# A graph attention stage with VectorE's and TensorE's work in each group put in another order, and its throwaway products left out

## What was changed

On TensorE the seventh sum (slot 6) moves behind the spread of the keys' second slot, the spread of the bounds and the fall of the node come ahead of the eighth sum, the differences come ahead of the last key product, and the six throwaway products are left out. On VectorE the second key product comes ahead of the weighing, the weighing of the last two pairs comes later, there are other additions around the scans, and the first key product of the group after next comes ahead of the scan across.

```diff
@@ on_tensor
                 sums_of(pe, j, h, range(2, 4))
                 if later:
                     turn_hot(pe, *later)
-                sums_of(pe, j, h, range(4, 7))
+                sums_of(pe, j, h, range(4, 6))
                 if more:
-                    keep_busy(pe, *more, 2, 6)
                     turn_scores(pe, *more)
                 if later:
                     places = places_of(*later)
...
                     row_of_ends(pe, *more)
                 if later:
                     key_of(pe, *later, 0, 1, places)
+                sums_of(pe, j, h, range(6, 7))
+                if more:
+                    spread_bounds(pe, *more)
+                    fall_of_node(pe, *more)
                 sums_of(pe, j, h, range(7, 8))
                 if later:
                     key_of(pe, *later, 1, 0, places)
                 if more:
-                    spread_bounds(pe, *more)
-                    fall_of_node(pe, *more)
+                    differences(pe, *more)
                 if later:
                     key_of(pe, *later, 1, 1, places)
-                if more:
-                    differences(pe, *more)
@@ on_vector
                 lower_sums(dve, c, j, h, places[0])
-                weigh_values(dve, j, h, 0)
-                c.wait()
                 if more:
                     multiply_keys(dve, *more, 1)
+                weigh_values(dve, j, h, 0)
                 weigh_values(dve, j, h, 1)
-                weigh_values(dve, j, h, 2)
+                c.wait()
                 add(dve, j, h, 0, places)
                 if more:
                     multiply_keys(dve, *more, 2)
-                weigh_values(dve, j, h, 3)
+                weigh_values(dve, j, h, 2)
                 add(dve, j, h, 1, places)
+                if more:
+                    multiply_keys(dve, *more, 3)
                 add(dve, j, h, 2, places)
                 if more:
-                    multiply_keys(dve, *more, 3)
                     sum_scores(dve, *more)
                 add(dve, j, h, 3, places)
-                add(dve, j, h, 4, places)
+                weigh_values(dve, j, h, 3)
                 if more:
                     scan_within(dve, *more)
+                add(dve, j, h, 4, places)
                 add(dve, j, h, 5, places)
                 if more:
                     join_slots(dve, c, *more)
                 add(dve, j, h, 6, places)
+                if later:
+                    multiply_keys(dve, *later, 0)
                 if more:
                     scan_across(dve, c, *more)
                 add(dve, j, h, 7, places)
-                if later:
-                    multiply_keys(dve, *later, 0)
```

## What the kernel has to compute

```python
q = (x @ Wq + bq).reshape(n, HEADS, DIM_OUT)
k = (x @ Wk + bk).reshape(n, HEADS, DIM_OUT)
v = (x @ Wv + bv).reshape(n, HEADS, DIM_OUT)
scores = jnp.einsum('ehd,ehd->eh', q[src], k[dst]) / jnp.sqrt(jnp.asarray(DIM_OUT, dtype=x.dtype))
m = jax.ops.segment_max(scores, dst, num_segments=n)
e = jnp.exp(scores - m[dst])
z = jax.ops.segment_sum(e, dst, num_segments=n)
p = e / jnp.maximum(z[dst], 1e-16)
out = jax.ops.segment_sum(v[src] * p[:, :, None], dst, num_segments=n)
```

## Where the time went without the edit

| | before |
|---|---|
| time, median of 3 | 7983.25 us (7977.16 to 7983.65) |
| the profiled execution's own time | 7990.19 us |
| its span | 7988.0 us |
| VectorE busy over the span | 5223.2 us (65%) |
| TensorE busy over the span | 6241.3 us (78%) |
| first attention: loop, roughly | 500 us to 2100 us of the span |
| throwaway products, this stage and the second attention | x1090, 306.4 us, mean 379 ns |

### Profiler output for the unedited kernel

How to read it: one execution, slowest core, us unless ns; L and a number is a source line. 1 busy time by engine, 2 the same in 40 slices (tenths; PEclk the granted TensorE clock), 3 DMA queues, 4 the chain that set the end, 5 groups by cost and what they waited for, 6 DMA issues and landing times. The chain is left out here.

```text
span 7988.0 us, 83414 instructions
## 1 busy us (share of the span) xinstructions
PE 6241.3 (78%) x23966; PEld 3641.9 (46%) x23966; DVE 5223.2 (65%) x11418; ACT 1233.0 (15%) x2942; POOL 4525.9 (57%) x4616
## 2 busy tenths in 40 slices
PE   1379999999657777788888799988888767777773
PEld 1136666666433333344444444433333345555552
DVE  8788999999966666544444444444444477777777
ACT  0022222222200000000000055400000032222221
POOL 1005555555367777777777611177777546666660
PEclk9999999999866566688889799955656689999997
DMA  0156666666633333354444544433333444444453
GB/s 8 62 206 176 177 179 177 179 178 178 169 113 97 96 97 97 100 126 133 135 131 132 126 158 168 156 105 101 103 101 102 108 143 114 117 117 113 114 112 98
DMA packets 451659, 1018.41 MB, mean 127 GB/s; under 512 B 122952, under 2 KB 212486, under 8 KB 444573
## 3 DMA queue, kind: packets, MB, share of 16 engines
q0 software_dynamic: 240960, 702.53, 32.8%
q1 hardware_dynamic: 210269, 310.65, 11.9%
HBM read 851.98 MB, written 160.61 MB: 127 GB/s over the span
## 5 line engine op out<-in xcount | busy, mean ns | idle before, releaser
L809 PE MATMUL psum<-rows,oh 128*128 128x257 f32 (+1 forms) x5280 | 2417.0, 572 | 672.2 <-DMA rows<-h_tab,src_i 202.4
L809 PEld LDWEIGHTS psum<-rows,oh 128*128 128x128 f32 x5280 | 1167.8, 262 | 1871.2 <-issue 1085.1
L732 POOL DMA_INDIRECT rows<-qv_tab,src_i x880 | 840.3, 955 | 1210.2 <-SPq L2746 547.1
L818 DVE TENSOR_TENSOR acc<-acc,psum 128x257 f32 (+1 forms) x1760 | 741.5, 421 | 1111.3 <-PE psum L809 984.1
L1301 POOL DMA_INDIRECT rows<-xh_tab,src_i x880 | 866.7, 985 | 581.7 <-PE psum L1381 270.6
L751 POOL DMA_INDIRECT rows<-h_tab,src_i x880 | 914.4, 1039 | 291.2 <-issue 245.5
L751 POOL DMA_INDIRECT rows<-hw_tab,rel_i x880 | 873.0, 992 | 283.7 <-issue 267.8
L751 POOL DMA_INDIRECT rows<-h_tab,wts x880 | 867.7, 986 | 268.1 <-issue 250.7
L818 DVE TENSOR_TENSOR kh<-kh,psum 128x257 f32 x880 | 370.8, 421 | 634.4 <-PE psum L809 599.8
L1381 PE MATMUL psum<-rows,oh 128*128 128x272 f32 x1760 | 603.2, 461 | 197.3 <-issue 196.0
L936 PE MATMUL psum<-kh,oht 128*128 x1760 | 530.8, 404 | 30.4 <-DVE rows L1101 23.3
(11 more groups left out here) (413 smaller groups left out, 8533.1 us busy)
## 6 DMA issues: line engine op xcount, KB each, us to landing
wts<-hots SPq DMA_DIRECT2D x220, 256.0 KB
hw_tab<-acc SPq DMA_DIRECT2D x50, 1024.0 KB, 4.1
rows<-part_tab SPq DMA_DIRECT2D x50, 512.0 KB, 5.6
hots<-oh SPq DMA_DIRECT2D x74, 256.0 KB, 2.7
rows<-qv_tab,src_i POOLq DMA_INDIRECT x880, 3.7
rows<-h_tab,src_i POOLq DMA_INDIRECT x880, 2.8
rows<-h_tab,wts POOLq DMA_INDIRECT x880, 2.8
rows<-hw_tab,rel_i POOLq DMA_INDIRECT x880, 2.8
```

The costliest lines, as they stand in the source:

```text
L732: nc.gpsimd.indirect_dma_start(rows[:, b, 0:width], None, table, bass.IndirectOffsetOnAxis(index, 0)).then_inc(ring[b], 16)
L809: mm = nc.tensor.matmul(slot_bank(n, plan), oh[:, n % RING // GROUP, n % GROUP], row, start=True, stop=True)
L818: nc.vector.tensor_tensor(to, to, slot_bank(n, plan), ALU.add).then_inc(acc_done, 1)
```

## Expected

VectorE was taken to set the stage's pace. Minus 0.75 us a group for two waits and plus about 0.85 for a new one gave plus 0.1, roughly 10 us: 7,990 us, 8 times in 10 between 7,925 and 8,065.

## Timing with the edit

The edit cost 2.4% of the run time.

The changed kernel takes 8176.71 us (median of 8 runs, 8158.94 to 8184.83), the kernel before beside it 7978.63 us (8 runs). The ratio is 1.0245, 95% interval 1.0234 to 1.0256: 2.4% slower, some 198 us. The profiled execution has a span of 8161.4 us, against 7988.0 before.

A forecast was written before the change was run, and what follows sets the result against it.

The forecast's parts named there:

- no change: Whole kernel: the likeliest case, 7,990 us; chance 0.28 of within 0.2%, 0.36 of faster, 0.36 of slower.
- dropping them frees nothing: TensorE's throwaway products: they lie in time spent waiting for the score sums, so leaving them out gains no time.
- strongest way to be slower: TensorE without throwaway products: granted clock dips as in the second attention, 0.92; 0.5 us more a group gives 8,045 us.
- Two waits gone: VectorE before the scan across and the slot join: both waits vanish, minus 0.75 us a group, 83 us in all.
- A new wait of 0.85 us before the second key product: VectorE after lowering the sums: TensorE's last key product comes about 1.5 us after the scan's end, 0.65 us covered.
- The order's sum: First attention's groups: waits removed and the new wait add up to plus 0.1 us a group, roughly 10 us.

## Looking back

### Why the prediction was wrong

The prediction was no change, 7,990 us, with 7,925 to 8,065 as its range; 8176.71 us is far above.

**The main cause.** Without the throwaway products TensorE's granted clock falls to half (a dip) in 57 of the 109 groups measured, and such a long group takes 16.83 us instead of 13.80: 173 of the 180 us that the stage lost. With the six products a group put back into the changed kernel, and nothing else touched, the ratio went from 1.0245 to 1.0025, the clock from 0.84 to 1.00 in the same window. The Trainium skill, page "TensorE: Matmul & The Clock Gate", section "HAM oscillation — how this bites in real kernels", tells of a kernel whose TensorE waits for DMA in every step of its loop and starts the next step at the half clock. This trace agrees in part: TensorE waits in every group, 1.6 us, but the clock falls in 57 of 109.

**The step that failed: the sum put nothing down for the throwaway products left out.** Its reason, "dropping them frees nothing", was right of their time: they filled time in which TensorE waited for the scores. But they held the clock, which the sum left at 1.00. The prediction had a lower clock only as its strongest way to be slower, taking the second attention's clock of 0.92 for its measure and 0.5 us more a group, 8,045 us. It measured 0.83 to 0.84 and 1.65 us a group on average (179.8 us over 109), over three times that. The second attention was a poor model: it keeps its own throwaway products, 436 of them, and its clock is 0.92 before and after. What the trace of before would have given is the idle time to come: 48.8 us over 58 groups before the scores' product, 0.84 us, plus 1.46 us of throwaway products that fill the time just ahead of it, in every group (2.0 us was measured in the old order without them, 1.6 us in the changed one). And it could be seen that a dip has a price: TensorE was busy 367 us of 400 in that stage, some 43 of them with throwaway products, and the other 324 us could not fit into 400 at half clock.

**Two waits gone: right.** VectorE's waits before the slot join and before the scan across, 0.75 us a group before, are 0.02 us (0.0 and 1.0 us over 52 groups).

**A new wait of 0.85 us before the second key product: right in kind, 0.62 us in size.** At full clock it is 1.62 us from the scan's end to the key product (1.5 forecast), of which 0.62 us is idle time ahead of the key product. Another 0.24 us of idle time within these 1.62 us, which the prediction didn't name, came ahead of the lowering of the sums: VectorE waits there for its own last addition, and before a key product stood between the two. With the last key product put ahead of the differences again, and the throwaway products in, the idle time vanished and a group took 13.19 us: ratio 0.9936.

**The order's sum, 0.1 us a group slower: right.** At full clock a group takes 13.80 us after and 13.70 before. In part this is luck, since the unnamed 0.24 us made up for a wait forecast 0.23 us too long. The order with its throwaway products measured 1.0025 (1.0014 to 1.0037); the forecast of 10 us was 1.0013. The rest of it is seven longer groups.

**What the parts don't show by themselves.** Leaving the products out of the old order cost only 0.61%, with 15 long groups, though TensorE idles longer there ahead of the scores, 2.0 us. In the changed order TensorE has a second idle stretch in groups at full clock, 0.66 us before the first two sums, as it waits for the weighing that now follows a late key product. Three throwaway products in it, with the longer stretch left open, brought the long groups from 57 to 26 and the ratio from 1.0245 to 1.0097. Taking that stretch away by the place of the key product left 37 long groups. So both halves of the change feed the dips, and together they cost more (2.45%) than one by one (0.25% and 0.61%). Neither the longest stretch nor the sum of the idle time gives the number of dips: at full clock TensorE idles for 2.3 us a group in the old order without the products (15 long groups), and for only 2.0 us with the last key product first and no products (37). Which groups dip, and why, is left open.

### What to carry to other kernels

Products whose result nobody reads can be worth more than their place on the engine shows: before taking them out, add the idle time that they fill to the wait behind them, and ask whether TensorE at half clock would still keep up with the stage's bound; here it was busy for 324 us of 400 without them, and couldn't. Judge such a change apart from a change of order: here leaving out the same six products cost 0.6% in the old order and 2.2% in the new one, which has a second idle stretch. The order itself was worth having: with the products kept and the last key product put first, the kernel took 7932.26 us, 0.64% less than before (ratio 0.9919 to 0.9952). When an operation is put ahead of another to end a wait sooner, look at what stood behind it: here the differences went ahead of one key product, which VectorE, by the same change, wanted 0.6 us earlier than it came.

### What the runs showed of the hardware that was not expected

- Groups with the same idle stretch fare differently: in the changed kernel, groups with 1.66 us of it ahead of the scores are found both at 13.80 us and at 17 us (it is the median of the 52 short groups and of the 57 long ones).
- The granted clock falls late: in the group shown TensorE idles from 1401.4 to 1403.04 us, and the clock is still 1.00 until 1404 us, when TensorE has been busy again for about one us. In 54 of the 57 long groups the clock falls 1.0 to 2.1 us after the first product on the scores starts. The dips cost the work behind the wait.
- Their pattern depends on the order. In the old one without throwaway products no group over 16.5 us is followed by another such; they come seven or eight groups apart, once five (spacings 8, 8, 5, 8, 7, 7, 8, 8, 8, 8, 8, 8), with all but two of the others at 13.70 us. In the changed one 36 of 47 such groups are followed by another, in runs of up to seven. That a dip helps to bring the next was only seen, not tested.
- In the one-us windows shown, the clock is 1.00 or 0.50, and between them only in the two windows that hold a change (0.74 and 0.64). The Trainium skill, page "TensorE: Matmul & The Clock Gate", section "What's actually happening", has two states as well, 1.2 and 2.4 GHz; by that the trace agrees.
